# Regrouping an attention step's fp32 matmuls and interleaving the first expert tile with the last shared products

## The edit

In a step of attention, TensorE now projects three parts first, then does the transposes and (in odd steps) the sums of squares together, then the fourth part, then `attend` and `scores` together, then the output tiles and the values. ScalarE copies the fourth projection behind the exponentials in every step, and VectorE adds output tiles behind the low parts of the attended tokens (odd steps) or behind the score maxima (even steps, and tile 2). In the feed-forward part the first slot tile's transposes go ahead of the last shared `down`, its `expert_up` halves stand among the `shared_rows`, and one of the weight subtractions (`weights_lo(2, 2, 1)`) moves behind the additions of the shared rows.

```diff
--- before.py
+++ after.py
@@ -609,29 +609,25 @@
 
             def step(s, it=0):
                 if s + 1 < UNITS:
-                    project(s + 1, it, 0)
-                    project(s + 1, it, 1)
+                    for j in range(3):
+                        project(s + 1, it, j)
                 if 1 <= s <= UNITS:
                     attn_transpose(s, it)
-                if s + 1 < UNITS:
-                    project(s + 1, it, 2)
                 if s % 2 == 1 and s >= 3:
                     square_sums((s - 3) // 2, it)
                 if s + 1 < UNITS:
                     project(s + 1, it, 3)
                 if 1 <= s <= UNITS:
                     attend(s - 1, it)
+                if s <= 2:
+                    keep_busy(4, 6)
+                if s + 1 < UNITS:
+                    scores(s + 1, it)
                 if s >= 3:
                     if s % 2 == 1:
-                        output_tiles((s - 3) // 2, it, (0, 1))
+                        output_tiles((s - 3) // 2, it, (0, 1, 2))
                     else:
                         output_tiles((s - 4) // 2, it, (3, 4))
-                if s <= 2:
-                    keep_busy(4, 6)
-                if s >= 3 and s % 2 == 1:
-                    output_tiles((s - 3) // 2, it, (2,))
-                if s + 1 < UNITS:
-                    scores(s + 1, it)
                 if 1 <= s <= UNITS:
                     values(s - 1, it)
 
@@ -844,27 +840,28 @@
                 l.then_inc(pe_yt, 1)
 
             down(EARLY - 2)
+            pe.wait_ge(ld_we, 16 * EXPERTS)
+            x_transposes(0)
             down(EARLY - 1)
-            for t in range(TILES):
+            expert_up(0, 0)
+            shared_rows(0)
+            shared_rows(1)
+            expert_up(0, 1)
+            x_transposes(1)
+            for t in range(2, TILES):
                 shared_rows(t)
-            pe.wait_ge(owner_ready, 1)
-            pe.wait_ge(ld_we, 16 * EXPERTS)
-            e_next = expert_of(0)
-            x_transposes(0)
-            for j in range(SLOT_TILES):
+            e_last, e_next = 0, expert_of(1)
+            for j in range(1, SLOT_TILES):
                 e = e_next
                 expert_up(j, 0)
-                if j == 0:
-                    x_transposes(1)
-                if j >= 1:
-                    hidden_transposes(j - 1)
+                hidden_transposes(j - 1)
                 expert_up(j, 1)
-                if 1 <= j < SLOT_TILES - 1:
+                if j + 1 < SLOT_TILES:
                     x_transposes(j + 1)
-                if j + 1 < SLOT_TILES:
+                    if j + 1 == EXPERTS:
+                        pe.wait_ge(owner_ready, 1)
                     e_next = expert_of(j + 1)
-                if j >= 1:
-                    expert_down(j - 1, e_last)
+                expert_down(j - 1, e_last)
                 e_last = e
 
             hidden_rows = [a[:, :, :].rearrange("p a n -> p (a n)") for a in hh]
@@ -1003,17 +1000,13 @@
 
             def step(s, it=0):
                 if s + 1 < UNITS:
-                    proj_copy(s + 1, it, 0)
-                    proj_copy(s + 1, it, 1)
+                    for j in range(3):
+                        proj_copy(s + 1, it, j)
                 if 1 <= s <= UNITS:
                     attn_hi(s - 1, it)
-                if s + 1 < UNITS:
-                    proj_copy(s + 1, it, 2)
-                if s % 2 == 0 and s >= 1 and s + 1 < UNITS:
-                    proj_copy(s + 1, it, 3)
                 if 0 <= s < UNITS:
                     exponentials(s, it)
-                if (s == 0 or s % 2 == 1) and s + 1 < UNITS:
+                if s + 1 < UNITS:
                     proj_copy(s + 1, it, 3)
                 if s % 2 == 0 and s < UNITS:
                     hd = s // 2
@@ -1130,6 +1123,8 @@
                 if v + 1 < EARLY:
                     silu(v + 1)
                 hidden_hi(v)
+                if v == EARLY - 1:
+                    columns_hi(0)
                 if v == 1:
                     act.wait_ge(ld_3[1], 16)
                     copy(w3s[0][:, 1, :], r3[:, 1, :]).then_inc(hi_3, 1)
@@ -1140,7 +1135,6 @@
             e_hi = W_RING
             act.wait_ge(pe_dn, EARLY)
             copy(yT[:, 0, HALF:TOK], ps[:, 6, 0:HALF]).then_inc(y_second, 1)
-            columns_hi(0)
             columns_hi(1)
 
             def expert_silu(j):
@@ -1386,22 +1380,18 @@
                 adding = s >= 3
                 if 0 <= s < UNITS:
                     row_sum(s, it)
-                if adding:
-                    add_tiles(hd, it, tiles[0:1])
-                if 0 <= s < UNITS:
                     row_reciprocal(s, it)
-                if adding:
-                    add_tiles(hd, it, tiles[1:2])
-                if 0 <= s < UNITS:
                     lambda_scale(s, it)
                 if 1 <= s <= UNITS:
                     ax_lo(s - 1, it)
                 if adding and s % 2 == 1:
-                    add_tiles(hd, it, [2])
+                    add_tiles(hd, it, tiles)
                 if s == 0:
                     weigh_first()
                 if s + 1 < UNITS:
                     row_max(s + 1, it)
+                if adding:
+                    add_tiles(hd, it, [2] if s % 2 == 1 else tiles)
                 if 1 <= s <= UNITS:
                     o_lo(s - 1, it)
 
@@ -1677,7 +1667,7 @@
             weights_lo(0, 0, 1)
             for v in range(2, EARLY):
                 ffn_step(v)
-                if v in (2, 4, 6, 8):
+                if v in (2, 4, 6):
                     weights_lo(1 + (v - 2) // 4, 1 + (v - 2) // 4, (v - 2) // 2 % 2)
             e_lo = W_RING
 
@@ -1697,6 +1687,7 @@
                 V.scalar_tensor_tensor(slot[:, j:j + 1], xrow[:, r, 0:1], xrow[:, r, XW - 1:XW], spare[:, j:j + 1],
                                        ALU.min, ALU.min).then_inc(slot_ready, 1)
 
+            columns(0)
             dve.wait_ge(pe_dn, EARLY - 1)
             for k in range(DC):
                 V.tensor_copy(yT[:, k, 0:HALF], ps[:, 4 + k, 0:HALF]).then_inc(y_first, 1)
@@ -1738,10 +1729,10 @@
             dve.wait_ge(scattered, 16 * 2 * TILES)
             y_add(0)
             y_add(1)
-            columns(0)
             columns(1)
             for t in range(2, TILES):
                 y_add(t)
+            weights_lo(2, 2, 1)
             for j in range(SLOT_TILES):
                 expert_hidden(j)
                 if 1 <= j < SLOT_TILES - 1:
```

## What the kernel has to compute

```python
# attention, per head: two softmaxes of 128-wide scores, one subtracted
A1 = jnp.einsum('bhqd,bhkd->bhqk', Q1, K1) * scaling
A2 = jnp.einsum('bhqd,bhkd->bhqk', Q2, K2) * scaling
attn = softmax(A1) - lam * softmax(A2)
O = jnp.einsum('bhqk,bhkd->bhqd', attn, V)
O = O / sqrt(mean(O * O) + EPS) * rms_scale * (1.0 - LAMBDA_INIT)
out = jnp.einsum('bne,de->bnd', O_heads_side_by_side, Wo)
# feed-forward: top 2 of 8 experts, and a shared expert
h = silu(einsum('tc,ech->eth', xf, W1)) * einsum('tc,ech->eth', xf, W2)
y = einsum('eth,ehc,te->tc', h, W3, w)
y = y + (silu(xf @ Ws1) * (xf @ Ws2)) @ Ws3
```

## Where the time went without the edit

| | |
|---|---|
| median of 3 runs | 319.81 us (319.06 to 320.52) |
| the profiled execution | 319.53 us, span in the trace 317.7 us |
| TensorE matmuls | 302.4 us busy, 95% of the span, 2295 instructions |
| VectorE / ScalarE / GpSimd | 70% / 53% / 48% |
| granted TensorE clock | 0.998 over the span, 9 tenths or more in each of 40 slices |
| chain of work that ended last | PE 78%, VectorE 9%, DMA 4%, issue 3%, GpSimd 3% |

### Profiler output for the unedited kernel

The page is one execution under the profiler, slowest core; times in us unless marked ns, Lnnn a source line. Parts: engine busy times, 40 slices in busy tenths (PEclk is TensorE's granted clock), DMA queues, the critical chain, the costliest instruction groups (busy, mean ns, idle before and its releaser), DMA issues.

```text
span 317.7 us, 6584 instructions
## 1 busy us (share of the span) xinstructions
PE 302.4 (95%) x2295; PEld 289.1 (91%) x2295; DVE 221.7 (70%) x530; ACT 167.0 (53%) x374; POOL 152.7 (48%) x167
## 2 busy tenths in 40 slices
PE   7998989999999999999999999999979999999993
PEld 7888979999999999999999999889968999999972
DVE  2987586766567665676687856688857888886225
ACT  3852647555665556554565533355526778663300
POOL 2372327756667566765664566417700442222214
PEclk9999999999999999999999999999999999999999
DMA  7921697070420704305046001003421222220052
GB/s 248 312 106 51 191 298 278 18 258 0 157 121 0 274 0 126 146 0 206 1 126 245 29 0 36 0 2 116 143 59 51 70 66 68 83 69 35 35 161 79
DMA packets 17816, 33.85 MB, mean 107 GB/s; under 512 B 2780, under 2 KB 11548, under 8 KB 16764
## 3 DMA queue, kind: packets, MB, share of 16 engines
q1 hardware_dynamic: 16572, 30.21, 29.1%
q0 software_dynamic: 1216, 3.28, 2.8%
HBM read 26.91 MB, written 6.57 MB: 105 GB/s over the span
## 4 chain that ended last, share of the span: by engine, by line
PE 78%; DVE 9%; DMA 4%; issue 3%; POOL 3%; ACT 1%; SPq 1%; POOLq 0%; DVEq 0%
PE ps L418 18%; PE ps L420 15%; PE ps L419 15%; PE ps L830 7%; PE ps L549 6%; PE ps L520 5%; PE ps L572 3%; PE ps L428 3%; DMA region<-in_x 2%; PE ps L819 2%; DMA ygot<-result_scratch 1%; PE ps L534 1%; PE ps L783 1%; DVE bns L1224 1%; DVE split_region L1234 1%
## 5 line engine op out<-in xcount | busy, mean ns | idle before, releaser
L1903 POOL DMA_INDIRECT result_scratch<-yrow,slot x16 | 18.5, 1155 | 54.6 <-DVE yrow L1717 54.6
L418 PE MATMUL ps<-hT,qks 128*128 128x288 f32 x128 | 39.8, 311 | 0.0
L934 ACT ACTIVATE oT<-ps,cst 128x288 fp32r<-128x288 f32 x32 | 16.0, 500 | 43.2 <-PE ps L420 43.2
L419 PE MATMUL ps<-hT,qks 128*128 128x288 f32 x128 | 37.7, 295 | 0.0
L420 PE MATMUL ps<-hT,qks 128*128 128x288 f32 x128 | 37.7, 294 | 0.0
L934 ACT ACTIVATE qkT<-ps 128x288 f32<-128x288 f32 x64 | 26.0, 410 | 20.9 <-PE ps L420 20.8
L1819 POOL TENSOR_TENSOR prob<-prob,rsum 108x648 f32<-108x648 f32 x15 | 19.1, 1270 | 35.5 <-DVE rsum L1331 35.5
L1343 DVE SCALAR_TENSOR_TENSOR hx<-ps,rinv,hx 128x256 f32<-128x256 f32 (+1 forms) x40 | 19.2, 480 | 15.4 <-PE ps L420 11.2
L1667 DVE TENSOR_TENSOR weu<-we,weu 128x704 fp32r<-128x704 f32 x32 | 27.4, 889 | 0.5
L418 PE MATMUL ps<-weu,xcol 128*128 128x352 f32 x64 | 24.9, 389 | 0.9 <-DVE xcol L1694 0.9
L1321 DVE TENSOR_REDUCE ssum<-prob 108x6 f32<-108x648 f32 x16 | 13.1, 820 | 16.4 <-ACT prob L988 16.4
(11 more groups left out here) (203 smaller groups left out, 943.8 us busy)
## 6 DMA issues: line engine op xcount, KB each, us to landing
we<-in_wexp SPq DMA_DIRECT2D x8, 1088.0 KB, 5.4
qk_raw<-in_wqk SPq DMA_DIRECT2D x8, 512.0 KB, 6.7
slot_scratch<-zero SPq DMA_DIRECT2D x1, 2064.0 KB, 10.4
xrow<-slot_scratch SPq DMA_DIRECT2D x16, 129.0 KB, 2.1
v_raw<-in_wv SPq DMA_DIRECT2D x8, 256.0 KB, 2.9
o_raw<-in_wo SPq DMA_DIRECT2D x8, 256.0 KB, 3.0
region<-in_x SPq DMA_DIRECT2D x4, 384.0 KB, 5.8
r<-in_w SPq DMA_DIRECT2D x5, 256.0 KB, 2.8
```

The costliest lines, as they stand in the source:

```text
L418: nc.tensor.matmul(o, lhs[0], rhs[0], start=first, stop=False)
L419: nc.tensor.matmul(o, lhs[0], rhs[1], start=False, stop=False)
L934: return nc.scalar.activation(o, i, ACT.Copy, scale=scale)
L1903: G.indirect_dma_start(ys_dram, bass.IndirectOffsetOnAxis(slot[:, j:j + 1], 0), yrow[:, j % 3, :], None, bounds_check=2 * TOK + SLOTS - 1) ...
```

## A guess before measuring

TensorE was taken as the bound in both places, busy 95% of the span. 319.8 - 1.6 - 1.2 - 0.4 - 0.1 = 316.5 us, brought to 316.7 us by shorter copy slack; range 314.8 to 319.0 us.

## On the chip

The edit saved 0.59% of the run time.

The changed kernel takes 318.41 us (median of 20 runs, 317.54 to 321.12); the kernel before, run 20 times beside it, 320.65 us. The ratio is 0.9941 with a 95% interval of 0.9921 to 0.9960: by that ratio 1.9 us faster, where 3.1 us were forecast (the two medians, as they stand, lie 2.2 us apart).

What follows compares the result with a forecast made beforehand.

Steps and rivals of the forecast that it cites:

- The returns to split products: Attention steps from 3 on: two returns saved in each of six odd steps, one in six even, 18 x 0.09 = 1.6 us.
- leaving fp32 less often: Attention: fewer switches out of fp32 may save a little on the other side too; 0.4 us added.
- The values' wait in even steps: Even attention steps: value products' wait for VectorE's pair, about 0.2 us, should go; six times, 1.2 us.
- Slack for copies: Attention: shorter slack for the transposed attention's copy, taking the forecast from 316.5 to 316.7 us.
- the danger: Attention's twelve steps: later copies hold TensorE up, 4.9 us in all, giving 321.6 us; slower was given 0.06.
- The expert part: First expert tile: earlier start becomes a longer wait for hidden rows behind a 0.89 us weight subtraction; 0.1 us gain.

Runs made afterwards that it cites:

- run 20: Not a run's label: part of "run 20 times beside it", the count of runs of the kernel before, unchanged; median 320.65 us.

## Review

### Why the prediction was right in direction and too large

The measured gain is 1.9 us (ratio 0.9941, 0.9921 to 0.9960) against 3.1 us forecast. The main cause of the gain is not that plain fp32 matmuls stand together, but that VectorE no longer adds output tiles ahead of the low parts of the attended tokens, which the value products wait for (1.78 us of attention), and that the first expert tile starts earlier (0.7 us). A "split product" below is one that is made of three fp32r matmuls, a "return" the step from plain fp32 matmuls back to such a product. Point by point:

- **The returns to split products, forecast at 18 x 0.09 = 1.6 us, and 0.4 us more for leaving fp32 less often: the step that failed.** The 0.09 us was read rightly from the spacing behind a plain group (0.22 us from the first split product to its successor, 0.14 one product later), but it was taken for a cost that goes away when two groups are joined. It mostly comes back within the groups. From start to start, in an odd step the joined transposes and sums of squares took 0.26 and 1.13 us, 0.22 and 1.09 apart; attended tokens and scores 1.29 and 1.04 joined, 1.26 and 1.01 apart; about 0.14 us of the 0.18 saved came back there. Odd steps fell only from 10.92-10.94 to 10.89-10.91 us. With the additions moved on VectorE alone and every matmul in its old place, even steps took 8.93 us, with the whole change 8.95. What is left for all the joining: with the change and a relieved step 13 (VectorE's weight split moved behind the subtraction of the maxima) the stretch of attention (from step 3 to the first shared up product, 146.29 us before) took 144.31 us, with VectorE's move alone 144.51, so 0.2 us in the place of 2.0, net of what the later copies may cost. The spacing was no sure sign of a return either: in the kernel before, the third output tile's first product, behind another split product, is followed after 0.22 us too. What in the engine makes a plain group longer beside another plain one isn't shown.
- **The values' wait in even steps, forecast at 6 x 0.2 = 1.2 us: right, and somewhat larger.** Moving the additions alone shortened attention by 1.78 us in the profiled execution (the whole kernel took 319.33 us, ratio 0.9972, an interval of 0.9938 to 1.0005 that doesn't show it by itself): 0.24 in each of the four even steps of the loop (steps 4 to 11), and more behind the loop, where step 12 had a gap of 1.32 us from scores to values, and step 14 one of 1.32 and values of 1.86. All of this is kept in the change.
- **Slack for copies, taken off at 0.2 us: the danger was named, its place was not.** In the steady even steps the attended tokens took 1.34 us where 1.26 to 1.29 is usual; what held them isn't shown. The real loss was in step 13 alone, 0.68 us: there VectorE splits shared weights (1.36 and 1.38 us) ahead of the maxima, so exponentials and the copy behind them are late, and scores that follow the attended tokens at once have no output tiles left to hide it. With that split moved behind the subtraction, step 13 took 11.01 us against 11.73. Looking at steady steps only, the prediction never read the step in which another stage's work had been put.
- **The expert part, forecast at 0.1 us: wrong in size, 0.7 us.** Alone it made the kernel 0.7 us faster (ratio 0.9978, 0.9964 to 0.9992). Two things were weighed and one of them rightly: the weight subtraction does lengthen the wait for the hidden rows, 0.32 to 1.12 us, and with it put back the stretch from the last shared up product to the first hidden transposes was 0.71 us shorter still, 9.11 us against 9.82. But the tile's transposes, low parts and first product filled idle time in front of the last shared product and behind the shared rows (waits of 1.01 and 0.93 us before, of 0.39 and 0.28 us with the change), and the earlier start was worth 1.4 us in all (9.11 us against 10.54 before); the prediction said that the earlier start "turns into a longer wait" and never counted that idle time.

The account closes: 1.78 us from VectorE's order and 0.2 us from the joining, less 0.7 us in step 13, gives 1.3 us in attention, as seen; with 0.7 us of the expert part it is 2.0 us, against 1.9 us measured. That the sum missed by no more than 1.2 us is in part luck: it had 1.8 us too much for the returns and 0.5 too little for lost slack, and against these 0.6 us too little each for the values' wait and for the expert part.

### What to carry to other kernels

A longer spacing behind a change of matmul kind is not yet a saving: compare a joined and a separate group from start to start over the whole group, not at its edge, and look whether the same spacing stands where no kind changes. Before moving a product ahead of the work that hid its inputs, read the step with the least slack (the first and last ones, and those with another stage's work woven in), not the steady one. And a small reorder on the engine that feeds the waiting one can be worth more than the regrouping that it was made for (here 1.78 us of attention against 0.2); try it alone first.

### What the runs showed of the hardware that was not expected

- **VectorE beside GpSimd.** The same subtraction of 64x256 elements took 1.38 us when it began at 161.05 during a GpSimd subtraction that ended at 162.15, and 0.42 us when it began at 163.78, behind one that had ended at 163.60. The GpSimd lines of the changed kernel, and then of the run with the split moved:

```profile
159.55 1.33 POOL L1768 TENSOR_TENSOR vs<-v_raw,vs 128x512 fp32r<-128x512 f32 x1
160.83 1.32 POOL L1768 TENSOR_TENSOR os<-o_raw,os 128x512 fp32r<-128x512 f32 x1
```

```profile
160.43 1.33 POOL L1769 TENSOR_TENSOR vs<-v_raw,vs 128x512 fp32r<-128x512 f32 x1
161.72 1.88 POOL L1769 TENSOR_TENSOR os<-o_raw,os 128x512 fp32r<-128x512 f32 x1
```

  The Trainium skill, page "SBUF — State Buffer", section "SBUF: two separate sides", says that VectorE, in an instruction with two inputs in SBUF or in a mode that uses two ports, and GpSimd share one pair of ports as an exclusive lock: whichever starts first has it for its whole instruction, and the other blocks. The trace agrees: both slow VectorE instructions, 1.36 and 1.38 us, end 0.1 to 0.3 us behind the end of a GpSimd instruction (160.88 and 162.15). With the split moved, the subtraction of the maxima stood in its place, began at 160.54 during the first GpSimd line and took 1.90 us, against 0.82 in the change; GpSimd's next instruction, which began while it still ran, took 1.88 us against 1.32. So what GpSimd does beside step 13's weight split goes into the split's length, and with it into the wait of the scores. No run moved GpSimd's work, and the cast took 1.36 to 1.37 us beside GpSimd in each of these traces, so how much of the wait would go with it isn't shown.

- **The granted clock at the routing stage.** In some profiled executions the granted clock fell there from full (2.4 GHz) to half (1.2 GHz) for some us. It does not go with the change: it fell with the attention part alone, with the expert part alone and with the scores put back behind the output tiles, and stayed full in the kernel before, in the whole change and in the three other runs. The stretches 206 to 209 and 209 to 211.5 us before, and then with the attention part alone (us, busy us of each engine, granted clock, DMA share, GB/s):

```profile
206.00:209.00 3.00, 3.00 (x28) 2.93 (x28) 1.98 (x11) 2.15 (x4) 0.00 (x0) 1.00 0.02 5
209.00:211.50 2.50, 2.06 (x30) 1.74 (x28) 1.95 (x17) 0.71 (x2) 1.18 (x1) 1.00 0.00 0
```

```profile
206.00:209.00 3.00, 3.00 (x24) 2.92 (x24) 2.63 (x20) 1.65 (x2) 0.36 (x1) 0.80 0.02 5
209.00:211.50 2.50, 2.50 (x25) 2.10 (x23) 1.74 (x9) 1.41 (x3) 0.83 (x1) 0.56 0.00 0
```

  In both, TensorE was busy without a break from 206 to 209 us, so these rows do not show why it fell in one alone. The stretch from the first to the last shared up product took 26.94 to 27.03 us in the three executions with the fall, and 26.30 to 26.32 in the five others. A difference of 0.7 us between two profiled spans of this kernel can be that alone, which is why the stages above are compared one by one.
